# LayerNorm moved into the first attention unit, with head pair 0 alone projected there

**Profiler page.** One profiled execution on the slowest core, in us unless ns is written; L12 is line 12 of the kernel. 1 busy time (PEld: TensorE's weight loads), 2 busy tenths in 40 slices (PEclk: granted clock), 3 DMA queues, 4 the chain that ended last, 5 costly groups with the idle time before them and its releaser, 6 DMA issues.

```text
span 4549.8 us, 57558 instructions; the slowest of 8 cores (4535.4 to 4549.8 us)
## 1 busy us (share of the span) xinstructions
PE 3437.4 (76%) x14770; PEld 1189.8 (26%) x14770; DVE 3359.5 (74%) x4001; ACT 4092.8 (90%) x4275; POOL 216.3 (5%) x360
## 2 busy tenths in 40 slices
PE   5878777877888777877766777777777777787774
PEld 4543222422243222322222212111221122111112
DVE  5657777777777777677755887788788887777666
ACT  3459999899989999899986999999999999999980
POOL 1210000000010000000001000000000000000000
PEclk9778999799897998777687868976988688655557
DMA  7753333233332333333347111121112111211100
GB/s 222 230 182 117 93 103 101 88 112 104 100 122 75 94 103 102 113 109 107 110 133 136 62 45 44 43 82 43 45 45 81 42 45 42 73 45 45 45 30 23
DMA packets 235787, 402.30 MB, mean 88 GB/s; under 512 B 30162, under 2 KB 198098, under 8 KB 225748
## 3 DMA queue, kind: packets, MB, share of 16 engines
q1 hardware_dynamic: 210388, 318.90, 23.9%
q0 software_dynamic: 25088, 79.71, 5.8%
HBM read 335.58 MB, written 71.30 MB: 89 GB/s over the span
## 4 chain that ended last, share of the span: by engine, by line
ACT 65%; issue 17%; PE 9%; DVE 7%; DMA 1%; ACTq 1%; DVEq 0%; SPq 0%; POOL 0%; POOLq 0%
ACT tb L102 53%; ACT eb L102 10%; PE bg L93 3%; PE pj L93 3%; DVE wb L120 3%; PE op L93 1%; DVE stat L425 1%; PE sc L94 1%; ACTq L52 1%; PE trp L98 1%; PE sc L93 1%; ACT th L102 1%; DVE rt L116 0%; ACT xn L102 0%; DMA vxb<-vd 0%
## 5 line engine op out<-in xcount | busy, mean ns | idle before, releaser
L102 ACT ACTIVATE tb<-sc,mub 128x1024 bf16<-128x1024 f32 x2048 | 3334.4, 1670 | 124.8 <-PE sc L94 92.3
L102 ACT ACTIVATE eb<-sc 128x1024 bf16<-128x1024 f32 x2048 | 3203.9, 1584 | 0.0
L120 DVE SCALAR_TENSOR_TENSOR wb<-tb,eb 128x1024 bf16<-128x1024 bf16 x2048 | 2501.4, 1223 | 876.6 <-ACT eb L102 796.7
L94 PE MATMUL sc<-qt,kb 64*128 64x512 bf16 x4096 | 973.9, 462 | 882.8 <-ACT eb L102 878.2
L93 PE MATMUL op<-wb,vb 128*128 128x512 bf16 x4096 | 1582.1, 476 | 22.2 <-DVE s1b L106 20.3
L94 PEld LDWEIGHTS sc<-qt,kb 64*128 64x128 bf16 x4096 | 256.0, 96 | 1931.5 <-issue 1930.6
L93 PEld LDWEIGHTS op<-wb,vb 128*128 128x128 bf16 x4096 | 249.1, 103 | 652.2 <-issue 652.2
L93 PE MATMUL bg<-xnt,b_wk 128*128 128x512 bf16 x768 | 211.7, 386 | 0.0
L93 PE MATMUL bg<-b_wv,xnt 128*128 128x256 bf16 x1536 | 211.6, 276 | 0.0
L93 PEld LDWEIGHTS bg<-b_wv,xnt 128*128 128x128 bf16 x1536 | 152.4, 99 | 73.8 <-issue 6.5
L102 ACT ACTIVATE xn<-xb,rn,rs 128x1024 bf16<-128x1024 f32 x64 | 78.8, 1233 | 92.3 <-DVE rn L120 92.3
(11 more groups left out here) (158 smaller groups left out, 1904.1 us busy)
## 6 DMA issues: line engine op xcount, KB each, us to landing
vb<-vd SPq DMA_DIRECT2D x512, 192.0 KB, 2.4
kb<-ktd SPq DMA_DIRECT2D x512, 128.0 KB, 2.4
xnt<-xnd SPq DMA_DIRECT2D x48, 1024.0 KB, 5.9
xb<-xkv SPq DMA_DIRECT2D x64, 512.0 KB, 8.1
vd<-vev POOLq DMA_DIRECT2D x128, 192.0 KB, 3.8
vxb<-vd SPq DMA_DIRECT2D x128, 192.0 KB, 2.5
xnd<-xnt POOLq DMA_DIRECT2D x16, 1024.0 KB, 8.7
ktd<-kev POOLq DMA_DIRECT2D x128, 128.0 KB, 2.2
```

The costliest lines, as they stand in the source:

```text
L94: return lambda e: e.matmul(out, lhsT, rhs, start=start, stop=stop, tile_position=tp)
L102: return lambda e: e.activation(out, in_, func, **kw)
L120: return lambda e: e.scalar_tensor_tensor(out, a, s, b, op0=op0, op1=op1)
```

**Timings so far.**

| what | value |
|---|---|
| time, median of 3 | 4562.34 us (4553.93 to 4562.97) |
| the profiled execution: its time, its span | 4551.35 us, 4549.8 us |
| busy: ACT, PE, DVE | 4092.8 us (90%), 3437.4 us (76%), 3359.5 us (74%) |
| `tb`, `eb`: 2048 each, busy | 3334.4 us, 3203.9 us (they overlap) |
| ACT in a middle stretch, 2050 to 2150 us | 99.99 us busy of 100 |
| chain of waits, by engine | ACT 65%, issue 17%, PE 9%, DVE 7% |

**Computes.**

```python
n = (x - mean) / sqrt(var + 1e-6) * ln_gamma + ln_beta          # LayerNorm of all tokens
q, k, v = split_heads(n @ Wq.T + bq), split_heads(n @ Wk.T + bk), split_heads(n @ Wv.T + bv)
s = q @ k.T / 8
w = sigmoid(s - mu) * exp(s)
a = (w / w.sum(-1)) @ v
x = layernorm(x + merge_heads(a) @ Wo.T + bo)                     # eps 1e-5
prev = shift x by one token
xr, xk = mu_r * x + (1 - mu_r) * prev, mu_k * x + (1 - mu_k) * prev
x = layernorm(x + sigmoid(xr @ W_r.T) * (relu(xk @ W_k.T) ** 2 @ W_v.T))
```

**Change tried.** LayerNorm, transposes and the projection of pair 0 are issued from within the loop over attention steps: step `n` carries tile work `n + 16`, so 16 such slots come ahead of the first step. The transposes use one PSUM bank, and the projections there the other one. Pair 0 takes all four query chunks first; the other pairs are projected in four passes (`[1, 2]`, `[3, 4]`, `[5, 6]`, `[7]`) behind units 1 to 17. Keys, queries and values are loaded as soon as their own block of 512 tokens is projected. The limits of the scheduler change, epilogues go one piece to a step, and the last stage of the FFN alternates its two products. The lines that are removed from the old stage stand in the listing above; they and small renamings are left out here.

```diff
@@ -24,6 +24,8 @@
 NW = 6
 MAGIC = float(0x5F3759DF)
 PAUSE = None
+PASSES = [[0], [1, 2], [3, 4], [5, 6], [7]]
+LEAD = 16
 
 
 class Mark:
...
         att_ok, o_ok = {}, [None]
         att_rd = {}
 
+        def att_of(p, c):
+
+            return att0[c - 2][:] if p == 0 and c >= 2 else att[c % 3][:, p, :]
+
+
         first = ExitStack()
...
         def load_w(q):
+            lo, hi = 128 * PASSES[q][0], 128 * PASSES[q][-1] + 128
             for w in ("wk", "wv", "wq"):
                 SP.wait(*wst_free[w])
-                wok[(q, w, "ld")] = SP.dma(dW[w], wst[w][:].rearrange("p c n -> p (c n)"),
-                                           wp_d[w][q])
+                wok[(q, w, "ld")] = SP.dma(
+                    dW[w], wst[w][:, :, 0:hi - lo],
+                    wp_d[w].rearrange("p (c n) -> p c n", c=NB)[:, :, lo:hi])
 
...
         def proj_v(q, g, x, ring):
+            ps = PASSES[q]
+            np_ = len(ps)
             e = nev[1] % 2
             nev[1] += 1
-            for h in range(2):
+            per = 4 // np_
+            for h in range(np_):
                 b = ring.take()
                 PE.wait(ring.free[b], wok[(q, "wv")])
-                for jj in range(2):
-                    j = 2 * h + jj
+                for jj in range(per):
+                    j = per * h + jj
                     for c in range(NB):
-                        f = mm(ring.banks[b][:, 256 * jj:256 * (jj + 1)],
+                        f = mm(ring.banks[b][:, 128 * np_ * jj:128 * np_ * (jj + 1)],
                                xnt[x][:, c, 128 * j:128 * (j + 1)],
-                               wbf[q % 2]["wv"][:, c, :], c == 0, c == NB - 1)
-                        if jj == 0 or c < NB - 1:
+                               wbf[q % 2]["wv"][:, c, 0:128 * np_], c == 0, c == NB - 1)
+                        if jj < per - 1 or c < NB - 1:
                             PE.run(f)
                         else:
                             tok = PE.sig(f)
-                        yield (270, 0)
+                        yield (270 if np_ == 2 else 180, 0)
...
         def group(q, g, x, ring):
             PE.wait(xn_ok[x])
-            for i in range(2):
+            for i in range(len(PASSES[q])):
                 tok = yield from proj_rows(q, g, x, ring, "wk", i, bke, ktd, st_k)
+            if g < NC:
+                for i in range(len(PASSES[q])):
+                    tok = yield from proj_rows(q, g, x, ring, "wq", i, bqe, qd, st_q)
             tok = yield from proj_v(q, g, x, ring)
-            if g < NC:
-                for i in range(2):
-                    tok = yield from proj_rows(q, g, x, ring, "wq", i, bqe, qd, st_q)
             if g == NG - 1:
                 tok = yield from proj_x(q, x, ring)
                 wok[(q, "done")] = tok
             xn_rd[x] = tok
...
+            g_done[(q, g)] = tok
 
 
         ps = ExitStack()
         sc = [ps.enter_context(nc.psum_tensor(f"sc{i}", [128, 1024], F32)) for i in range(2)]
         op = [ps.enter_context(nc.psum_tensor(f"op{i}", [128, 512], F32)) for i in range(2)]
-        ring = Ring([ps.enter_context(nc.psum_tensor(f"bg{i}", [128, 512], F32))[:]
-                     for i in range(2)])
-        PE.wait(*pro_end)
+        bg = [ps.enter_context(nc.psum_tensor(f"bg{i}", [128, 512], F32)) for i in range(2)]
+        ring = Ring([t[:] for t in bg])
+        ring1 = Ring([bg[1][:]])
+        trp = bg[0][:].bitcast(BF16)
+
+
+        NT = S // 128
+        pro = ExitStack()
+        xb = [sb(pro, f"xb{i}", [128, D]) for i in range(8)]
+        xn = [sb(pro, f"xn{i}", [128, D], BF16) for i in range(4)]
+        dX = marks("dx", 8)
+        x_ld, x_nm, x_tr, x_ev, g_rs = {}, {}, {}, {}, {}
+        st_x = {}
+
+        def load_x(t):
+            if t >= 8:
+                SP.wait(x_nm[t - 8])
+            x_ld[t] = SP.dma(dX[t % 8], xb[t % 8][:], xkv_d[128 * t:128 * (t + 1), :])
+
+        def norm_step(s):
+
+            t = s - 5
+            if 0 <= t < NT:
+                g, j = t // 4, t % 4
+                x = g % 3
+                ACT.wait(x_tr[t])
+                if j == 0:
+                    if g >= 3:
+                        until((0, g - 3), g_done)
+                    ACT.wait(xn_rd[x], (dXS[x], dXS[x].v) if dXS[x].v else None)
+                x_ev[t] = ACT.sig(act(xnt[x][:, :, 128 * j:128 * (j + 1)],
+                                      trp.rearrange("p (b w) -> p b w", b=NB), AF.Identity))
+                if j == 3:
+                    xn_ok[x] = x_ev[t]
+                    POOL.wait(x_ev[t])
+                    st_x[g] = POOL.dma(dXS[x], xnd[g], xnt[x][:].rearrange("p b w -> p (b w)"))
+                    jobs.append(group(0, g, x, ring1))
+            t = s - 4
+            if 0 <= t < NT:
+                g, j = t // 4, t % 4
+                ACT.wait(g_rs[g], x_tr.get(t - 4))
+                x_nm[t] = ACT.sig(act(xn[t % 4][:], xb[t % 8][:], AF.Identity,
+                                      scale=rs[:, g % 2, j:j + 1], bias=rn[:, g % 2, j:j + 1]))
+                if t + 8 < NT:
+                    load_x(t + 8)
+            if s < NT:
+                DVE.wait(x_ld[s])
+                for h in range(2):
+                    tok = DVE.sig(lambda e, h=h: e.bn_stats(
+                        stat[:, s % 4, h, :], xb[s % 8][:, 512 * h:512 * (h + 1)]))
+                DVE.wait(tok)
+                DVE.step(lambda e: e.bn_aggr(
+                    mv[:, s % 4, :], stat[:, s % 4, :, :].rearrange("p a b -> p (a b)")))
+                if s % 4 == 3:
+                    g = s // 4
+                    if g >= 2:
+                        DVE.wait(x_nm[4 * (g - 2) + 3])
+                    it = newton(4, 1e-6, g % 2)
+                    while True:
+                        try:
+                            next(it)
+                        except StopIteration as stop:
+                            g_rs[g] = stop.value
+                            break
+
+        def turn_step(s):
+
+            t = s - 4
+            if 0 <= t < NT:
+                PE.wait(x_nm[t], x_ev.get(t - 1))
+                for b2 in range(NB):
+                    f = tr(trp[:, 128 * b2:128 * (b2 + 1)],
+                           xn[t % 4][:, 128 * b2:128 * (b2 + 1)], idb[:])
+                    if b2 < NB - 1:
+                        PE.run(f)
+                    else:
+                        x_tr[t] = PE.sig(f)
+
+        load_w(0)
+        for t in range(8):
+            load_x(t)
+        for _ in prep(0, ring1):
+            pass
+        load_w(1)
+        PE.wait(tok_id)
+        ACT.wait(tok_mub)
+
 
         def passes():
             nx = [0]
-            order = [(q, g) for q in range(1, 4) for g in range(NG)]
+            order = [(q, g) for q in range(1, len(PASSES)) for g in range(NG)]
...
-        units = [(p, c) for p in range(NB) for c in (0, 1)]
-        units += [(p, c) for c in (2, 3) for p in range(NB)]
+        units = [(0, c) for c in range(NC)]
+        units += [(p, c) for p in range(1, NB) for c in (0, 1)]
+        units += [(p, c) for c in (2, 3) for p in range(1, NB)]
...
         def behind(pe_max, dve_max):
             debt[0] = max(0.0, debt[0] - pe_max)
             debt[1] = max(0.0, debt[1] - dve_max)
-            while epis and debt[1] < dve_max:
-                r = advance(epis)
-                debt[1] += r[1]
-            while jobs and debt[0] < pe_max and debt[1] < dve_max:
+            if epis and debt[1] < 0.3:
+                debt[1] += advance(epis)[1]
+            while jobs and debt[0] < pe_max and debt[1] < dve_max + 0.15:
                 r = advance(jobs)
...
         def slot(n):
-            if (n + 10) % 4 == 0 and 0 <= (n + 10) // 4 < NU * NG:
-                G = (n + 10) // 4
-                if G % NG == 0:
-                    until((units[G // NG][0], NG - 1), st_v)
-                load_k(G)
-            if (n + 8) % 4 == 0 and 0 <= (n + 8) // 4 < NU * NG:
-                load_v((n + 8) // 4)
-            if (n + 12) % KS == 0 and 0 <= (n + 12) // KS < NU:
-                load_q((n + 12) // KS)
+            s = n + LEAD
+            for G in range(NU * NG):
+                if n == 4 * G - (10 if G >= NG else 5):
+                    until((units[G // NG][0], G % NG), st_k)
+                    load_k(G)
+                if n == 4 * G - (8 if G >= NG else 2):
+                    until((units[G // NG][0], G % NG), st_v)
+                    load_v(G)
+            for u in range(NU):
+                if n == u * KS - (12 if u else 5):
+                    until(units[u], st_q)
+                    load_q(u)
+            if s < NT + 6:
+                norm_step(s)
             if 0 <= n < NS:
                 weights(n)
             if n >= LAG:
                     epis.append(epilogue(n // KS - 1))
             if 0 <= n < NS:
                 product(n)
-                behind(1500, 0.6)
+            if s < NT + 6:
+                behind(3700, 1.5)
+                turn_step(s)
```

(174 more changed lines are left out.)

**Forecast.** The prediction took ScalarE to bound the attention steps, kept half idle by the normalise-and-project stage ahead of them. It summed 4562 - 35 (first unit) - 15 (bursts) + 10 (drain) to about 4522 us, range 4450 to 4600.

**After the run.** The edit saved 2.6% of the run time.

The kernel takes 4440.38 us (median of 4 runs, 4438.48 to 4445.36) against 4558.47 us in the runs of before beside it: the ratio is 0.9743, 95% interval 0.9726 to 0.9760.

A forecast was written before the change was run, and what follows sets the result against it.

The forecast's parts named there:

- The first unit: First attention unit, with LayerNorm and projection laid beside its steps: it should end some 35 us earlier.
- Four tiles with four steps: In the first unit's overlap: about 23 us against 25.4 before, a gain of 2.4 x 13.5 = 32 us.
- the other terms: First unit: hand-over and halved first weights give some 15 us, query projections of the first chunks take 12 back.
- The wait of ScalarE for the chain: First unit, once in four slots: ScalarE waits 6 us for product, eviction, value products and transposes, with one projection bank.
- the ideal of the overlap: First unit: 13.5 x 8.8, some 119 us, if only ScalarE's own work counted over 54 overlapping steps; most expected lost.
- The rival: Single-bank hand-overs cost twice as much: four tiles with four steps take 29 us, time about 4605 us; chance of slower 0.26.
- The bursts of the passes: Later, three passes each ended in a burst of about 19.7 us; finer loads and a larger limit save 15 us in all.
- The drain: End of the single-row attention: it gets fewer steps to hide in, so its drain, ending on loads, grows by 10 us.

**Why the prediction was wrong by a factor of three.**

**The main cause.** The change was described as an overlap of LayerNorm with the first attention unit, and its time was sought there. The kernel before with nothing but the new scheduler rule and limits takes 4448.28 us, against 4554.66 us for the kernel before beside it; the whole change takes 4440.38 us. The scheduler carries some 106 of the 118 us. With the old scheduler and all the rest of the change the kernel takes 4601.44 us, 47 us more than before; put in last, the scheduler is thus worth 161 us, and the two parts of the change do not simply add. The 8 us between the new scheduler alone and the whole change come from runs beside different runs of before, and the intervals of the two ratios (0.9743 to 0.9781 and 0.9726 to 0.9760) overlap: that the new structure gains anything on top is not settled.

**How it works.** Before, the pieces of an epilogue (the division that follows each unit, in small VectorE operations) were issued until a step's VectorE limit of 0.6 us was used up, and the other background work had the rest, which was nothing: after each unit's end no background matmul ran on TensorE for 24 us or more of the unit's 123 us, while ScalarE went on with its steps. The projections and the single-row attention then were late, and were issued without a limit when they were needed, with ScalarE idle: a burst at a step that needs projected rows, a drain at the start of the second half. With one epilogue piece a step alone the gap was filled and the kernel before took 4504.76 us; with the larger limits alone the gap stayed and it took 4535.6 us. In the changed kernel, putting the old rule back (with its smaller room for VectorE) cost 149 us and the old limit of 1500 ns 56 us.

**A deadline.** What matters is whether the background work ends ahead of the step that needs it. The program loads the weights of the second half only when that work is done, so being late costs twice. Before, ScalarE waited 15.1 and 31.4 us in the drain and then 17.7 us more for the load; after, the single-row attention ended at 2481 us, ahead of step 1152 at 2543.1 us, and all three waits are gone.

**The first unit: the mechanism right, the sum close in part by luck.** Forecast: ends 35 us earlier; measured 32.7 us, or 30 by the medians of the eight cores. Four tiles with four steps were forecast at 23 us, where they took 25.4 one after the other, and take 23.68. So the overlap gained 1.7 us and not 2.4 on each of the 13.5 groups, 23 us in all where 32 were forecast; the other terms, put at 3 us together, must then be some 9 us, and were not measured apart. The wait of ScalarE for the chain of product, eviction, value products and transposes on a single bank was forecast at 6 us and is 5.34 us. This is why the first unit gains little more than a quarter of the 119 us that the forecast had worked out as the ideal of the overlap: ScalarE waits 98.4 us for transposes in all. The rival, that these hand-overs cost twice as much, did not come about.

**The bursts of the passes: one term left out.** Forecast were 15 us, for finer loads and a larger limit; measured are 37.6 us from step 64 to step 960 (from 32.7 to 70.3 us ahead). With only the old epilogue rule put back into the changed kernel, so with the causes that the forecast named, these steps gain some 12 us (median of the eight cores). One epilogue piece a step alone in the kernel before gains 19.6 us there, the whole new scheduler alone 48.7 us. What the forecast priced was sized about right; the new epilogue rule it put at nothing, without a reason.

**The drain: the step that failed.** "The single-row attention gets fewer steps to hide in, so its drain ... grows by 10 us". From step 960 to step 1152 the change gains 66 us instead. The prediction counted the steps that are left for this work, and took what a step lets through as given, though the diff changed both the limit and the rule. In the traces the work got more steps and not fewer: its first matmul ran in step 760 before, 264 steps ahead of the second half, and in step 865 after, 287 steps ahead of it, because the projections, which stand ahead of it in the background queue, were done sooner. The premise holds for the structure alone: with the old scheduler the work began in step 1002, 150 steps ahead, and the 128 steps around the drain and the load of the weights take 391.1 us against 317.0 before, 74 us more, seven times the forecast. With only the old epilogue rule put back they take 372.5 us, and the kernel takes 4589.75 us, some 35 us more than before. So without the new rule and its room for VectorE, which the forecast did not price, the change would have been a loss; that it came out faster, as forecast, was luck.

**Not forecast: what is given back.** From step 1152 to the end the lead falls by 26 us. 20.7 us of it are in the steps of the second half. From step 1280 to the last they take 1498.9 us, where they took 1481.2; with the limit of 1500 ns in the changed kernel 1490.6, with the new scheduler alone in the kernel before 1489.8, with the old scheduler in the changed kernel 1488.3. So about half of it goes with the scheduler and the rest with the structure. In the structure the background work of the second half has 14 units to run behind, where it had 16; whether that is the cause was not tested. The tail after the last step lies between 135.3 and 146.2 us on the eight cores, against 137.5 to 138.2 before. In the three runs that change only the scheduler of the changed kernel, and so keep its reordered FFN products, it lies between 135.0 and 137.4 us: the reorder gains a few microseconds at most, and was not tried alone.

**What to carry to other kernels.**

When a diff moves a stage and also touches the rule that issues background work, cost the two apart: the rule acts in every step, the stage only once. Look for stretches in which the bound engine runs on while the background has stopped; a scheduler whose one queue is served until a limit is used up starves the other, and the loss shows only later, as a burst or a drain where the work is due. For such work ask when it ends against the step that needs it, because a little less room in each step costs nothing while the work still ends ahead of that step, and tens of microseconds once it does not: 200 ns less for TensorE cost the changed kernel 56 us.

**What the runs showed of the hardware.**

Identity, tanh and exp alternate on ScalarE in the first unit of the changed kernel with no reload in between: the whole kernel holds three table loads of 1283 ns, as before, the first of them at 35.45 us ahead of the first Identity, the others at 420.05 and 2541.78 us, behind the first unit and ahead of the second half, and the first tanh follows an Identity at 79.97 us without a wait. The Trainium skill, "ScalarE: Activation LUTs", section "Table sets: the hidden batching unit", says that cheap functions such as identity are in every set; this trace agrees.

In the gap after a unit's end TensorE keeps only the four matmuls of each step, busy 6.64 of the 8 us from 592.3 us on, and its granted clock fell to 0.50, the 1.2 GHz level, in the stretch from 592.3 to 600.3 us. With the new scheduler alone in the kernel before, which fills the gap, it stayed at 1.00, the 2.4 GHz level, from 571.3 to 603.3 us. Steps took 122 to 123 us per 64 in either case, since ScalarE bounds them: in the gap at the lower level it was busy 8.00 of the 8 us.
